# A graph layer's edge messages: sorted placement and one-hot sums instead of merged scatter-adds

## The chip, the core and the metric

The kernel runs on one core of a Trainium2 chip. The metric is the device time of one execution in microseconds; the lower the better. PE is the matrix engine, DVE the vector engine, ACT the scalar engine, POOL GpSimd and SP the engine that only issues DMAs.

## The reference

Two graph layers over N = 6250 nodes of D = 256 features and E = 106250 edges, sorted by `dst`. In the first layer `ei = src`, `ej = dst`:

```python
x_ = concatenate((h[ei], h[ej], d2))           # 106250 x 513
msg = silu(x_ @ mW1 + mb1)
msg = layer_norm(msg, ln_g, ln_b)
msg = silu(msg @ mW2 + mb2)
agg = segment_sum(msg, ei, num_segments=6250)  # summed by src, though the edges are sorted by dst
y = silu(concatenate((h, agg)) @ uW1 + ub1) @ uW2 + ub2
x1 = layernorm(h + (h + y))
```

The second layer gathers `x1[src]`, takes the mean over `dst`, multiplies by `W`, adds `b`, applies relu, adds `x1` and normalises. All of it is fp32.

## The kernel before

Nodes stand in 50 blocks of 125 (`NB`, `BLOCKS`), edges in 831 tiles of 128. A *visit* is one tile against one block of destinations; a tile that crosses a block's border is visited twice, so there are 880 visits (`VISITS`), worked in 220 quads of four (`QUADS`, `QT`).

*Start.* SP loads edges and weights and writes zeros over four tables `sums` in DRAM (lines 344 to 346). DVE and PE compute the visit tables: source, key, place in the block, weight, block.

*x stage* (`pq_step`, 50 steps). `p = x @ mW1[0:256] + mb1` goes to the DRAM table `p_tab`, `q = x @ mW1[256:512]` stays in SBUF as `big`, split into three bf16 parts.

*Edge loop* (`step_0` of each engine, 220 quads with a lead of two and a lag of two). POOL gathers 128 rows of `p_tab` per visit (`gather_0`, line 463). DVE makes a one-hot of the destination's place (`one_hot`), PE turns it (`hot_columns`), ACT copies it, and PE multiplies it with `big` (`expand`, 12 bf16 products). DVE adds both (`pre`, line 1142), ACT applies silu, DVE takes mean and variance (`norm`) and normalises (line 1175), PE transposes (`norm_columns`, line 623), ACT applies gain and offset (line 835), PE multiplies with `mW2` (`main`, lines 648 and 649), ACT applies silu (`message`, line 842). Equal sources within a tile are summed before they leave: PE spreads the keys (`keys`, line 603), ACT compares them (`compare`), DVE counts earlier equals (`count_before`, line 1185), PE sums (`sum_same`, line 613), ACT copies the sums (`total`, line 850), and all but the first of a group go to a trash row. POOL adds the four tiles into the four tables with an indirect DMA that adds (`add`, line 475) and waits for the add of the quad before. Each engine runs its part of a step in the written order; an instruction that waits holds back all behind it on its engine.

*Block stage 0* (`block_0`, 50 steps): sum of the four tables, two products, silu, residual, statistics; then `normalise_all` and the store of `x1_tab`.

*Second layer* (`step_1`, `aggregate`): POOL gathers 832 tiles of `x1_tab` (line 504), PE sums each visit by a one-hot (line 736), DVE adds it into `rows` (line 1343). *Block stage 1* (`block_1`): mean, product with `W`, bias, relu, residual (line 1263), statistics, normalisation, store of the output (line 391).

## Time and profile before

| | us |
|---|---|
| median of 3 runs (4505.2 to 4509.51) | 4505.33 |
| the profiled execution | 4502.81 |
| its span in the profile | 4501.0 |
| PE, DVE, ACT, POOL busy | 3243.5, 2756.3, 1602.6, 3096.8 |
| mean granted TensorE clock (share of full) | 0.942 |

The profile is one execution. Busy time counts instructions at work; idle time is put down to what released the engine. An indirect DMA on POOL is busy while its descriptors are made, and its data land later. The stages in it: start and tables to 98 us, x stage to about 213, edge loop to 3006 with its drain to 3060, block stage 0 to 3236, second layer to 4363, block stage 1 to the end.

### The profile page before, as it was taken

How to read it: one execution, taken by the hardware profiler on the slowest of the kernel's cores; microseconds unless marked ns; L12 is line 12 of the kernel's file. 1: busy time of each engine (PE TensorE's matmuls, PEld its weight loads, DVE VectorE, ACT ScalarE, POOL GpSimd, SP SyncE). 2: the span in 40 equal slices, each digit the busy share in tenths (PEclk: the TensorE clock that was granted, in tenths of full speed). 3: DMA queues.
4: the chain of work that ended last, by engine and by line, in shares of the span. 5: the costliest groups of instructions: out<-in, count | busy, mean ns of one | idle time of the engine just before them, and what ended most of it. 6: DMA issues, size and time to landing. Idle time of an engine off the chain costs nothing.

```text
span 4501.0 us, 80268 instructions
## 1 busy us (share of the span) xinstructions
PE 3243.5 (72%) x17469; PEld 2352.9 (52%) x17470; DVE 2756.3 (61%) x13402; ACT 1602.6 (36%) x2993; POOL 3096.8 (69%) x2666
## 2 busy tenths in 40 slices
PE   5877777777777777777777777767767777777774
PEld 2365555555555555555555555556534444444442
DVE  4576666666666666666666666656754454454566
ACT  0355555555555555555555555543200000000001
POOL 0068888888888888888888888872177777777720
PEclk8999999999999999999999999998888888888898
DMA  8345455555555555555555555565433333333313
GB/s 285 108 73 83 83 84 83 82 83 83 84 83 83 82 83 84 83 82 83 83 84 83 83 83 82 84 129 149 147 103 104 104 104 104 105 104 104 104 54 101
DMA packets 311718, 437.85 MB, mean 97 GB/s; under 512 B 49696, under 2 KB 256636, under 8 KB 311420
## 3 DMA queue, kind: packets, MB, share of 16 engines
q0 software_dynamic: 208896, 339.90, 39.4%
q1 hardware_dynamic: 102524, 95.40, 7.0%
q14 instruction: 285, 2.33, 0.2%
q8 instruction: 13, 0.21, 0.0%
HBM read 273.86 MB, written 161.01 MB: 97 GB/s over the span
## 4 chain that ended last, share of the span: by engine, by line
POOL 27%; issue 20%; DMA 19%; PE 16%; ACT 7%; DVE 5%; SPq 4%; DVEq 1%; POOLq 0%; ACTq 0%
POOL sum L475 13%; POOL arena L463 13%; PE ps L736 9%; DMA arena<-x_tab,esrc 9%; DMA arena<-p_tab,idx 8%; ACT arena L850 3%; PE ps L739 3%; ACT arena L835 2%; DVE arena L1142 2%; PE ps L690 2%; ACT arena L814 2%; DMA sum<-arena,sidx 2%; SPq L345 1%; POOL arena L504 1%; PE ps L708 1%
## 5 line engine op out<-in xcount | busy, mean ns | idle before, releaser
L475 POOL DMA_INDIRECT sum<-arena,sidx x880 | 1405.3, 1597 | 290.7 <-issue 226.2
L463 POOL DMA_INDIRECT arena<-p_tab,idx x880 | 862.7, 980 | 490.9 <-issue 259.3
L504 POOL DMA_INDIRECT arena<-x_tab,esrc x832 | 796.1, 957 | 305.1 <-issue 139.8
L648 PE MATMUL ps<-w,arena 128*128 128x256 f32 x3520 | 889.7, 385 | 153.1 <-ACT arena L850 152.9
L736 PE MATMUL ps<-arena 128*125 x1760 | 662.9, 465 | 341.8 <-DMA arena<-x_tab,esrc 302.5
L648 PEld LDWEIGHTS ps<-w,arena 128*128 128x128 f32 x3520 | 601.7, 191 | 309.0 <-issue 185.3
L736 PEld LDWEIGHTS ps<-arena 128*125 128x125 f32 x1760 | 379.5, 226 | 608.7 <-issue 522.4
L1343 DVE TENSOR_TENSOR arena<-ps,arena 125x257 f32 x880 | 374.8, 426 | 512.1 <-PE ps L736 478.5
L1142 DVE TENSOR_TENSOR arena<-ps,arena 128x512 f32<-128x512 f32 x440 | 283.3, 686 | 648.7 <-DMA arena<-p_tab,idx 634.4
L636 PE MATMUL ps<-arena 128*128 x2640 | 370.8, 283 | 316.6 <-DVE arena L1142 315.7
L814 ACT ACTIVATE arena<-arena 128x512 f32<-128x512 f32 x440 | 274.3, 624 | 761.2 <-DVE arena L1142 761.2
L636 PEld LDWEIGHTS ps<-arena 128*128 128x128 bf16 x2640 | 254.2, 96 | 476.8 <-issue 402.1
L902 ACT ACTIVATE arena<-ps 128x250 f32<-128x250 f32 x50 | 19.0, 382 | 1215.2 <-PE ps L758 1215.2
L623 PE MATMUL ps<-ident,arena 128*128 128x128 f32 x1760 | 243.2, 282 | 277.0 <-DVE arena L1175 277.0
L842 ACT ACTIVATE arena<-ps 128x1024 f32<-128x1024 f32 x220 | 225.4, 1025 | 559.1 <-PE ps L649 559.1
L613 PE MATMUL ps<-arena 128*128 128x256 f32 x1760 | 419.3, 381 | 1.6 <-ACT arena L842 1.2
L739 PE MATMUL ps<-identh 128*128 128x512 bf16 x880 | 397.6, 452 | 0.0
L623 PEld LDWEIGHTS ps<-ident,arena 128*128 128x128 f32 x1760 | 191.2, 142 | 314.5 <-DVE arena L1175 240.0
L613 PEld LDWEIGHTS ps<-arena 128*128 128x128 f32 x1760 | 319.4, 192 | 37.6 <-issue 2.8
L835 ACT ACTIVATE arena<-ps,gb 128x512 f32<-128x512 f32 x440 | 336.3, 764 | 3.3 <-PE ps L623 3.2
L1152 DVE BATCH_NORM_STATS2 bst<-arena 128x6 f32<-128x256 f32 x880 | 329.3, 416 | 3.3 <-ACT arena L814 3.1
L1175 DVE TENSOR_SCALAR arena<-arena,mom,nwt 128x256 f32<-128x256 f32 x880 | 311.2, 416 | 8.0
(177 smaller groups left out, 4677.3 us busy)
## 6 DMA issues: line engine op xcount, KB each, us to landing
sum<-zeros SPq DMA_DIRECT2D x4, 6400.0 KB
arena<-sum SPq DMA_DIRECT2D x200, 128.0 KB, 2.1
arena<-p_tab,idx POOLq DMA_INDIRECT x880
sum<-arena,sidx POOLq DMA_INDIRECT x880
arena<-x_tab,esrc POOLq DMA_INDIRECT x832, 2.7
arena<-x_tab SPq DMA_DIRECT2D x50, 128.0 KB, 2.0
pxin<-in_x_dram SPq DMA_DIRECT2D x50, 112.0 KB
p_tab<-prow SPq DMA_DIRECT2D x50, 112.0 KB
```

Source lines behind the costliest of these rows:

```text
L463: pool.indirect_dma_start(out=gat[:, par, u, 0:D], out_offset=None, in_=p_tab[:, :], in_offset=bass.IndirectOffsetOnAxis(ap=idx[:, par, u: ...
L475: pool.indirect_dma_start(out=sums[u][:, :], in_=tot[:, par, u, :], in_offset=None, out_offset=bass.IndirectOffsetOnAxis(ap=sidx[:, par, u ...
L504: pool.indirect_dma_start(out=ring[:, tile % RING, 0:D], out_offset=None, in_=x1_tab[:, :], in_offset=bass.IndirectOffsetOnAxis(ap=esrc[:, ...
L613: last = nc.tensor.matmul(ps[:, PM + u // 2, u % 2 * D:(u % 2 + 1) * D], same[:, par, u, :], msg[:, par, u, 0:D], start=True, stop=True)
L623: last = nc.tensor.transpose(ps[:, PZ + h, u * P:(u + 1) * P], act[:, par, u, h * P:(h + 1) * P], ident[:, :])
L636: last = nc.tensor.matmul(ps[:, PP + u // 2, u % 2 * D:(u % 2 + 1) * D], hott[:, par, u, :], big[:, bass.ds(blocks_[u], 1), i, :].rearrang ...
L648: nc.tensor.matmul(to, zt[:, par, h, u * P:(u + 1) * P], w2[:, h, :], start=h == 0, stop=False)
L736: nc.tensor.matmul(ps[0:NB, u, 0:CW], same1[:, par, u, :], ring[:, bass.ds(at[u], 1), :].rearrange("p a c -> p (a c)"), start=True, stop=T ...
L739: nc.tensor.matmul(ps[:, PK, :], identh[:, :], identh[:, :].unsqueeze(1).to_broadcast([P, QT, P]), start=True, stop=True)
L835: nc.scalar.activation(zt[:, par, h, :], ps[:, PZ + h, :], ACT.Identity, bias=gb[:, h, 1:2], scale=gb[:, h, 0:1]).then_inc(s["zev"], 1)
L1142: nc.vector.tensor_tensor(act[:, par, 2 * v:2 * v + 2, :], ps[:, PP + v, :].rearrange("p (u d) -> p u d", u=2), gat[:, par, 2 * v:2 * v + ...
L1343: nc.vector.tensor_tensor(row, ps[0:NB, u, 0:CW], row, ALU.add).then_inc(s["acc"], 1)
```

## The change

The message of every edge is written once, by a plain indirect DMA, into `msg_tab`, at its rank in the order by source block; nothing is summed on the way, and the four `sums` tables and their zeroing are gone. There are two tables: one for quads 0 to 107, one for 108 to 219. A row holds 256 features, the key and padding (`MW` = 264 words).

The rank comes from counts. Beside the x stage DVE marks each edge's source block (`bucket_hot`, 51 buckets) and PE counts the marks (`histogram`, two of 408 columns per block step, 110 in all). After it DVE sums the counts up and builds the tables of the visits (some 50 small operations, two PE products). In the loop PE ranks the edges of a quad (`rank`: one product with a triangle, four with ones) and DVE turns that into row numbers (`place`).

The sums: a tile of 256 consecutive rows is read back by SP (`load_messages`, one register read and one DMA of 270 KB), DVE makes two one-hots of it (`message_hot`), PE multiplies (`collect`, two fp32 products) and DVE adds the result to the block's rows (`message_sum`). The first table takes 270 visits, ten in every four quads from quad 112 to 219 (3, 2, 3, 2); the second 275, after the loop (`last_visits`), with two PSUM banks in turn and nothing beside them.

Also: `big` is fp32, so `expand` is one fp32 product per visit in place of three bf16 ones; the one-hot is made already turned, by one compare of 512 columns against places that SP loads (`place_rows`, two DMAs per quad), and the weight row by DMA; the normalisation of a message moves from DVE to ACT (`norm`, four instructions, behind `message`); block stage 0 reads its sums from `rows`; POOL clears `rows` for the second layer during block stage 0; in block stage 1 ACT scales by the count after the product, POOL adds the bias, and the last normalisation is shared out: 20 blocks on DVE, 20 on ACT, 10 on POOL. PE's block stages are written out without loops.

Core of the diff:

```diff
+MW = 264
+BUCKETS = BLOCKS + 1
+PART_QUADS = (108, QUADS - 108)
+PART_ROWS = tuple(n * QT * P for n in PART_QUADS)
+CROWS = 2 * P
+CTILES = tuple(n // CROWS for n in PART_ROWS)
+CVISITS = (270, 275)
+CFROM = (0, 270)
+CALL = 545
...
+    msg_tab = [nc.dram_tensor(f"msg_tab{i}", (PART_ROWS[i], MW), f32, kind="Internal").ap() for i in range(2)]
...
+        SHARE = ((0, 3), (3, 5), (5, 8), (8, 10))
+        SWITCH = PART_QUADS[0]
+        def message_loop(eng, step):
+            def shared(k_, first, nth):
+                return [(first + j, j, nth + j // CSLOTS) for j in range(*SHARE[k_])]
...
+            def place_rows(q, par):
+                if later(q, 2):
+                    sp.wait_ge(e[0]["qexp"], q - 1)
+                sp.dma_start(lrow[0:NB, par, :], loc_tab[:, bass.ds(q * (QT * P), QT * P)].to_broadcast([NB, QT * P]))\
+                    .then_inc(e[0][f"loc{par}"], 16)
+                sp.dma_start(hott[NB:NB + 1, par, :, :].rearrange("p u n -> p (u n)"),
+                             wgt_tab[:, bass.ds(q * (QT * P), QT * P)]).then_inc(e[0][f"wgt{par}"], 16)
...
+            def load_messages(v, slot, part):
+                if later(v, CSLOTS):
+                    sp.wait_ge(s_cagg, v - CSLOTS + 1)
+                sp.load([load_reg], crow0[:, bass.ds(v, 1)])
+                first = sp.snap(load_reg, min_val=0, max_val=PART_ROWS[part] - CROWS)
+                sp.dma_start(crow[:, slot, :, :].rearrange("p i c -> p (i c)"),
+                             msg_tab[part][bass.ds(first, CROWS), :].rearrange("(p i) c -> p (i c)", i=2))\
+                    .then_inc(s_cload[slot], 16)
...
-            def add(q, par):
-                pool.wait_ge(e[0]["tot"], q + 1)
+            def place_messages(q, par, part):
+                pool.wait_ge(e[0]["msg"], 2 * (q + 1))
                 pool.wait_ge(e[0]["sidx"], q + 1)
-                if later(q, 1):
-                    pool.wait_ge(e[0]["added"], q * (16 * QT))
                 pool.sem_inc(s_turn_pool, 1)
...
                 for u in range(QT):
                     pool.indirect_dma_start(
-                        out=sums[u][:, :], in_=tot[:, par, u, :], in_offset=None,
-                        out_offset=bass.IndirectOffsetOnAxis(ap=sidx[:, par, u:u + 1], axis=0),
-                        compute_op=ALU.add).then_inc(e[0]["added"], 16)
-            def step_0(q, par):
+                        out=msg_tab[part][:, :], in_=msg[:, par, u, :], in_offset=None,
+                        out_offset=bass.IndirectOffsetOnAxis(ap=sidx[:, par, u:u + 1], axis=0))\
+                        .then_inc(e[0][f"add{par}"], 16)
+            def step_0(q, par, group):
...
+            def rank(q, par):
+                pe.wait_ge(s["oh"], q + 1)
                 if later(q, 1):
-                    pe.wait_ge(s["hev"], q)
+                    pe.wait_ge(s["base"], q)
+                to = ps[:, PK, 0:(QT + 1) * BUCKETS]
+                nc.tensor.matmul(to, lowerh[:, :], oh[:, par, :, :].rearrange("p u b -> p (u b)"), start=True, stop=False)
                 for u in range(QT):
-                    last = nc.tensor.transpose(psh[:, u, :], hot[:, par, u, :], identh[:, :])
-                last.then_inc(s["hott"], 1)
-            def keys(q, par):
...
-                pe.wait_ge(s["hev"], q + 1)
+                pe.wait_ge(s["hott"], q + 1)
+                pe.wait_ge(s[f"wgt{par}"], half_count(q) * 16)
                 if later(q, 1):
                     pe.wait_ge(s["pre"], 2 * q)
                 for u in range(QT):
-                    for i in range(PARTS):
-                        last = nc.tensor.matmul(ps[:, PP + u // 2, u % 2 * D:(u % 2 + 1) * D], hott[:, par, u, :],
-                                                big[:, bass.ds(blocks_[u], 1), i, :].rearrange("p a d -> p (a d)"),
-                                                start=i == 0, stop=i == PARTS - 1)
+                    last = nc.tensor.matmul(ps[:, PP + u // 2, u % 2 * D:(u % 2 + 1) * D], hott[0:NB + 1, par, u, :],
+                                            big[0:NB + 1, bass.ds(blocks_[u], 1), :].rearrange("p a d -> p (a d)"),
+                                            start=True, stop=True)
                 last.then_inc(s["qexp"], 1)
...
+            def step_0(q, par, group):
                 if live(q + 1, QUADS):
                     of = visit_blocks(pe, q + 1, block_regs)
                 if live(q - 1, QUADS):
                     norm_columns(q - 1, 1 - par)
-                if live(q - 2, QUADS):
-                    sum_same(q - 2, par)
+                for visit in group[0:1]:
+                    collect(*visit, PC, 1)
                 if live(q + 1, QUADS):
                     expand(q + 1, 1 - par, of)
+                for visit in group[1:2]:
+                    collect(*visit, PC, 1)
                 if live(q, QUADS):
-                    keys(q, par)
+                    rank(q, par)
                 if live(q - 1, QUADS):
                     main(q - 1, 1 - par)
-                if live(q + 2, QUADS):
-                    hot_columns(q + 2, par)
+                for visit in group[2:3]:
+                    collect(*visit, PC, 1)
...
+            def collect(v, j, nth, bank, banks):
+                pe.wait_ge(s_chot, v + 1)
+                if later(v, banks):
+                    pe.wait_ge(s_cacc, v + 1 - banks)
+                for i in range(2):
+                    last = nc.tensor.matmul(ps[0:NB, bank, 0:D], chot[:, j % 2, i, :], crow[:, j % CSLOTS, i, 0:D],
+                                            start=i == 0, stop=i == 1)
+                last.then_inc(s_cagg, 1)
...
+            def norm(q, par):
+                ac.wait_ge(s["shift"], q + 1)
                 for u in range(QT):
-                    nc.scalar.activation(same[:, par, u, :], ps[:, PK, u * P:(u + 1) * P], ACT.Square,
-                                         bias=key[:, par, u:u + 1], scale=-1.0).then_inc(s["apart"], 1)
-                ac.wait_ge(s["apart"], QT * (q + 1))
...
                 if later(q, 2):
-                    ac.wait_ge(s["ded"], q - 1)
+                    ac.wait_ge(s[f"add{par}"], half_count(q - 2) * (16 * QT))
+                    ac.sem_inc(s_turn_act, 1)
+                nc.scalar.activation(msg[:, par, :, D], vkey[:, bass.ds(q * QT, QT)], ACT.Copy).then_inc(s["msg"], 1)
                 nc.scalar.activation(msg[:, par, :, 0:D],
                                      ps[:, PM:PM + 2, :].rearrange("p b (u d) -> p (b u) d", u=2), ACT.Silu)\
                     .then_inc(s["msg"], 1)
...
+            def bucket_hot(to, first, n):
+                return nc.vector.tensor_tensor(to, vsb[:, bass.ds(first, n)].unsqueeze(2).to_broadcast([P, n, BUCKETS]),
+                                               nodes[:, 0:BUCKETS].unsqueeze(1).to_broadcast([P, n, BUCKETS]),
+                                               ALU.is_equal)
...
+            def one_hot(q, par):
+                dve.wait_ge(s[f"loc{par}"], half_count(q) * 16)
                 if later(q, 2):
-                    dve.wait_ge(s["keyt"], q - 1)
-                    dve.wait_ge(s["sidx"], q - 1)
+                    dve.wait_ge(s["qexp"], q - 1)
                     dve.sem_inc(s_turn_dve, 1)
-                nc.vector.tensor_copy(key[:, par, :], vkey[:, bass.ds(q * QT, QT)])
...
                 dve.wait_ge(s["newt"], (q + 1) * NEWTON_OPS)
-                for u in range(QT):
-                    last = nc.vector.tensor_scalar(act[:, par, u, :], act[:, par, u, :], m[:, 4, u:u + 1],
-                                                   nwt[:, par, 3, u:u + 1], ALU.subtract, ALU.mult)
-                last.then_inc(s["norm"], 1)
...
-                    dve.wait_ge(s["same"], q + 1)
+                if later(q, 2):
+                    dve.wait_ge(s["norm"], q - 1)
+                nc.vector.scalar_tensor_tensor(out=shift[:, par, :], in0=m[:, 4], scalar=-1.0, in1=nwt[:, par, 3],
...
+            def place(q, par, part):
+                if part == 0:
+                    dve.wait_ge(s["rank"], q + 1)
                     if later(q, 1):
-                        dve.wait_ge(s["dup"], QT * q)
-                nc.vector.tensor_tensor_reduce(out=scr[:, u, :], in0=same[:, par, u, :], in1=lower[:, :],
-                                               scale=1.0, scalar=0.0, op0=ALU.mult, op1=ALU.add,
-                                               accum_out=dup[:, par, u:u + 1]).then_inc(s["dup"], 1)
...
+            def message_hot(v, j, nth):
+                dve.wait_ge(s_cload[j % CSLOTS], nth * 16 + 16)
+                if later(v, 2):
+                    dve.wait_ge(s_cagg, v - 1)
+                    dve.sem_inc(s_turn_dve, 1)
+                for i in range(2):
+                    last = nc.vector.tensor_scalar(chot[:, j % 2, i, :], nodes[:, :], cboff[:, bass.ds(v, 1)],
+                                                   crow[:, j % CSLOTS, i, D:D + 1], ALU.add, ALU.is_equal)
+                last.then_inc(s_chot, 1)
...
+            def message_sum(v, j, nth, row, bank):
+                if isinstance(v, int) and v in CFROM:
+                    message_hot(v, j, nth)
+                if not isinstance(v, int) or v + 1 not in (CFROM[1], CALL):
+                    message_hot(v + 1, j + 1, nth + (1 if j % CSLOTS == CSLOTS - 1 else 0))
+                dve.wait_ge(s_cagg, v + 1)
+                if later(v, 1):
+                    dve.wait_ge(s_cacc, v)
+                nc.vector.tensor_tensor(row, ps[0:NB, bank, 0:D], row, ALU.add).then_inc(s_cacc, 1)
...
```

## Rows read from the trace of the kernel before

**Rows 1.** Two stretches: busy PE, PEld, DVE, ACT, POOL, clock, DMA share, GB/s.
```profile
254.00:3006.00 2752.00, 2021.00 (x12977) 1585.38 (x12975) 1802.59 (x10589) 1442.48 (x2595) 2226.00 (x1727) 1.00 0.51 83
...
4363.00:4501.00 138.00, 67.68 (x300) 44.39 (x300) 94.32 (x272) 19.01 (x50) 0.00 (x0) 0.86 0.32 94
```

**Rows 2.** The chain of waits from 2000 to 2026 us, shares by line.
```profile
by line: issue 27.6%; POOL sum L475 24.3%; POOL arena L463 21.8%; DMA arena<-p_tab,idx 21.1%; ACT arena L850 3.6%; ACT arena L835 3.0%; DVE arena L1142 2.7%; ACT arena L814 2.5%; ACTq L819 0.1%; POOLq L460 0.1%; ACTq L813 0.1%; POOLq L472 0
```

**Rows 3.** Groups of instructions by line: busy us, mean ns, idle before.
```profile
L475 POOL DMA_INDIRECT sum<-arena,sidx x880 | 1405.3, 1597 | 290.7 <-issue 226.2 <-ACT arena L850 45.6 <-DVE sidx L1204 15.7
...
L463 POOL DMA_INDIRECT arena<-p_tab,idx x880 | 862.7, 980 | 490.9 <-issue 259.3 <-DVE idx L1114 223.8 <-DMA sum<-arena,sidx 7.9
...
L1175 DVE TENSOR_SCALAR arena<-arena,mom,nwt 128x256 f32<-128x256 f32 x880 | 311.2, 416 | 8.0
...
L1185 DVE CUSTOM_DVE_ANT_0 scr<-arena,lower 128x128 f32<-128x128 f32 x880 | 235.4, 286 | 0.0
...
L1130 DVE TENSOR_SCALAR arena<-nodes,loc 128x125 bf16<-128x125 bf16 x880 | 231.9, 278 | 0.1
...
L1020 DVE TENSOR_SCALAR arena<-arena,next_v 128x880 f32<-128x880 f32 x7 | 4.7, 676 | 13.4 <-PE ps L557 13.4
...
L1361 DVE TENSOR_SCALAR arena<-arena,cnt 125x256 f32 (+1 forms) x50 | 17.0, 341 | 2.7 <-issue 2.4 <-PE ps L758 0.3
```

**Rows 4.** Timeline of one edge step: start us, length us, engine, line.
```profile
2005.42 0.61 PE L603 MATMUL ps<-identh,keyh 128*128 128x128 bf16 x8
...
2006.49 1.15 ACT L824 ACTIVATE arena<-ps,key 128x128 f32<-128x128 f32 x4
...
2006.74 1.10 PE L648 MATMUL ps<-w,arena 128*128 128x256 f32 x4 [0.72 <-ACT arena L850]
...
2010.92 1.02 ACT L842 ACTIVATE arena<-ps 128x1024 f32<-128x1024 f32 x1 [2.53 <-PE ps L649]
...
2012.25 1.09 PE L623 MATMUL ps<-ident,arena 128*128 128x128 f32 x8 [1.15 <-DVE arena L1175]
...
2013.08 1.60 PEld L613 LDWEIGHTS ps<-arena 128*128 128x128 f32 x8
```

**Rows 5.** Single lines: count, ns min/median/max, first and last start us.
```profile
L463 POOL DMA_INDIRECT arena<-p_tab,idx x880: 942/982/1139, 215.6 to 3006.6; - x176
...
L475 POOL DMA_INDIRECT sum<-arena,sidx x880: 1555/1579/1712, 253.9 to 3053.6; - x176
...
L1142 DVE TENSOR_TENSOR arena<-ps,arena x440: 671/682/693, 230.7 to 3014.3; 128x512 f32<-128x512 f32 x147
...
L885 ACT ACTIVATE arena<-arena x50: 404/406/410, 3070.0 to 3226.3; 125x256 f32<-125x256 f32 x50
```

**Rows 6.** Register reads and a load on the SP queue, by line.
```profile
L318 SPq TENSOR_LOAD <-down_i x1: 1230/1230/1230, 88.4 to 88.4; - x1
...
L312 PEldq TENSOR_LOAD <-vblk x220: 327/332/495, 226.4 to 2989.3; - x110
...
L400 SPq DMA_DIRECT2D arena<-x_tab x50: 328/333/432, 4363.4 to 4463.5; - x50
...
DMA to landing us min/median/max: 1.9/2.0/3.1
```

**Rows 7.** Timeline of the start, as in rows 4.
```profile
91.01 0.28 DVE L913 CAST b2p<-b2f 128x256 bf16<-128x256 f32 x1
...
97.06 1.09 PE L572 MATMUL ps<-ident,pxin 125*128 125x125 f32 x4 [18.02 <-DMA pxin<-in_x_dram]
```

**Rows 8.** Chain at block stage 0; then single lines, as in rows 5.
```profile
3064.41 1.07 PE ps L682 x4
...
L504 POOL DMA_INDIRECT arena<-x_tab,esrc x832: 950/957/1041, 3267.6 to 4315.9; - x167
...
L1263 DVE SCALAR_TENSOR_TENSOR arena<-arena x50: 424/426/429, 4367.3 to 4465.7; 125x256 f32 x44, 125x256 f32<-125x256 f32 x6
...
L391 SPq DMA_DIRECT2D out_dram<-arena x10: 318/1812/4497, 4474.4 to 4492.7; - x10
```

## What the change does to the time: a forecast

> **What bounds the kernel now.** I read the busy table by stretch first [rows 1]. The edge loop (254 to 3006 us) is 2752 of 4501 us, so the case is decided there. In it PE is busy 73%, DVE 66%, ACT 52%, POOL 81%; the shares alone accuse nobody. The chain of waits over one step does: 24% scatter-add (L475), 22% gather (L463), 28% "issue", and 21% the landing of a gather [rows 2]. The "issue" is POOL's pause of 0.30 us after each indirect DMA. Put together: four scatter-adds at 1.597 us, four gathers at 0.980 us [rows 3] and eight pauses of 0.30 us are 12.71 us. DVE's first add of a quad (L1142) starts at 230.7 in the first and at 3014.3 in the last of 220 quads [rows 5]: 2783.6 / 219 = 12.71 us. POOL, the engine that builds the descriptors of the indirect DMAs, is the whole step; everything else waits.
>
> **The change part by part.**
>
> *POOL, edge loop.* It still issues eight indirect DMAs per quad, now four gathers and four plain writes of 1056-byte rows; no wait for the earlier scatter stays. The trace has no plain indirect write. It is bounded by the gather, 0.98 us, below and the scatter-add, 1.60 us, above [rows 3]; a row of 1056 instead of 1024 bytes is still one row per partition. I take 0.98: like the gather it moves each row once, while the scatter-add must also read what it adds to. Step of POOL: 8 x 0.98 + 8 x 0.30 = 10.3 us (12.7 at the other end). The Trainium skill, "DMA: Bandwidth & Descriptors", sections "SDMA does more than copy" and "SWDGE vs HWDGE vs iDMA", says that a DMA operation is one read and one write descriptor and that an add reduces two streams; by it a plain write costs POOL what a gather does. No row here shows it.
>
> *The ring through PE and ACT.* The change moves the normalisation from DVE (L1175, four of 416 ns [rows 3]) to ACT, and there it stands behind `message`, which waits for PE's `main`. So a new closed ring appears: ACT norm(q-1), PE norm_columns(q-1), expand(q+1), rank(q), main(q-1), ACT message(q-1), ACT norm(q). Its pieces: norm_columns 0.83 (PE starts L623 at 2012.25 and the next loads at 2013.08); expand, now four fp32 products, that is eight instructions like L613's, whose loads take 1.60: 1.75; rank, five bf16 products with 765 columns in all, against 0.61 for 1024 columns in L603: 0.45; main 4.18 (L648 starts 2006.74, ACT takes the result at 2010.92) [rows 4]. ACT: message 1.02 [rows 4] plus a four-element copy, 0.15. Four normalisations of 256 columns: four of 128 took 1.15 (L824) [rows 4], one of 256 takes 0.406 (L885) [rows 5]; about 0.4 each, 1.6. Two hand-overs of 0.05. Sum 10.1 us. Both limits are near 10.3 in the first half: I take 10.3. What leaves PE (sum_same, keys, hot_columns, two thirds of expand's instructions) and ACT (compare, total, hot_columns) is spent before this ring closes.
>
> *DVE.* It works 1802.6 us in 216.5 steps, 8.3 us a quad [rows 1]. Gone are L1175, 311 us over 220 quads, L1185 (counting), 235, and L1130 (one_hot), 232 [rows 3], 3.5 us a quad, and with their small companions some 4. New: one compare of 512 columns, two operations of 204 columns on PSUM or SBUF, a product, a reduction and a bucket compare, some 2 us. With the waits between dependent steps it stays at 7 to 8 us. This costs nothing while the ring and POOL stand at 10.3.
>
> *Second half.* In quads 112 to 219, 108 of them, every four carry ten visits of the first part. A `collect` is two fp32 products, four instructions at L613's pace: 0.87 us of PE. Two of them stand inside the ring: +1.74. In every second quad a third stands behind `main`; DVE's sum of it (hot rows and add, 0.9) comes before shift(q), and message hides all but about 0.5. Steps of 11.85 and 12.35 us, mean 12.1, above POOL's 10.3. Bounds: 10.3, if PE's visits fall into waits, and 13.0, if each third visit also costs DVE's turn.
>
> *Start.* The 26 MB of zero writes vanish; the x loads behind them kept PE idle for 18.0 us before 97.06 [rows 7]. But DVE only reaches b2's split at 91.0 [rows 7], and now converts the tables and makes ten bucket histograms first, so the x stage starts near 96. It ran from there to the first gather at 215.6 [rows 5] in about 2.35 us a block; two histograms of 408 columns per block make that 2.45 on PE, end 220. Then the prefix sums and visit tables, some 50 small DVE operations in chains, 12.5 us; nothing hides them. Four gathers and their landing add 8. First add of a quad at 241 instead of 230.7: +10 (0 to +25).
>
> *Tail of the second part.* 275 visits with nothing beside them, where before came only the drain and the reading of four tables. Per visit PE 0.87; DVE two compares of 125 and one add of 256, about 0.8 plus waits; a load of 270 KB; on SP a register read and a DMA issue. SP's one register read took 1.23 us, its loads 0.33 to issue and 2.0 to land [rows 6]. Lower bound 0.87 (PE), upper 1.23 + 0.33 = 1.56 (SP in series). PE's register reads in the loop take 0.33 [rows 6], so I take 1.2, near the lower end: 330 us. This is the price of the change.
>
> *Block stage 0.* No tables to add, x copy gone. PE's products set the pace before and still do: nothing gained. From L682's first transpose (3064.4) to the first gather of the second layer (3267.6) [rows 8]: 203 us.
>
> *Second layer.* Untouched, POOL-bound: 832 gathers from 3267.6 to 4315.9 [rows 8], and 1096 us to the last sum. The clearing of rows moves to POOL, beside block stage 0; its 11 us on DVE were not on the path (the gathers ran on), so nothing.
>
> *Block stage 1 and end.* L1263 starts from 4367.3 to 4465.7 [rows 8], 2.0 us a block, all DVE with three waits. The mean goes to ACT as a scale, the bias to POOL, and PE no longer waits for DVE: PE 1.15, DVE about 1.05 with its one wait, POOL 0.6 to 1.2; I take 1.35, -33 us. The last normalisation is spread over three engines, but the stores of the output run from 4474.4 to 4492.7 [rows 8] and then set the end: -3 at most, counted within -33.
>
> **Sum.** 241 + 111 x 10.3 (1143) + 108 x 12.1 (1307) = 2691, the last quad's first add. Its way through to a placed message, and the first load: 27 (DVE 7, ACT and PE 9, four writes 5, landings and hand-over 6): 2718. Tail 330: 3048. Block stage 0: 3251. Second layer: 4347. End 138 - 33 = 105: a span of 4452. The profiled run is 4502.81 for a span of 4501.0, so 4454; it lies 2.5 under the median of 4505.33, within the spread of the runs. Forecast 4454, 51 us or 1.1% less. The 333 us won on POOL (219 x 12.71 against 2450) are nearly all handed back by the tail.
>
> **Rivals.**
> - *A. The plain write costs what the scatter-add costs.* Then the step stays at 12.71: +333, 4787. For: both are indirect writes to DRAM, and the durations hardly vary (1555 to 1712 against 942 to 1139 [rows 5]), so the kind of operation sets them. Against: the add is the other difference. It decides above 1.15 us a write. 13%. This is the rival on the slow side, and also the case in which the change does not do what it says.
> - *B. Visits hide.* If collects fall into PE's waits, the second half also runs at POOL's 10.3: 108 x 1.8 = 194 less, 4260. Against: in the ring PE has no wait but ACT's 2.8 us, and only the third visit falls there. 7%.
> - *C. Visits cost more.* SP takes 1.56 a visit in the tail (+99) and DVE's turn of 0.9 comes into each step of the second half (+97): 4650. For: the register read of 1.23 [rows 6]. 18%.
> - *D. DVE stops POOL.* The new compare of 512 columns is of the quick kind: 880 columns take 676 ns and 256 take 341 [rows 3], so 512 about 0.48. If descriptors can't be built meanwhile, the first half's step is 10.8: +53, 4507, no change. Against: gathers stay within 942 to 1139 ns [rows 5] though DVE works two thirds of the time. 7%. The rule is the Trainium skill's, "SBUF — State Buffer", section "Who interferes with whom": a VectorE operation in a two-port mode locks GpSimd out for its whole length; by it the spread should be wider than this trace has it.
>
> **Chances.** Forecast 55%, with a range of its own of 4380 to 4530. What this kernel's measurement can tell from no change is about 0.2%, 9 us. Faster by more: 45 of the 55, B, and 2 of D: 0.54. Same: 5.5 and 3.5 of D: 0.09. Slower: A, C and the rest: 0.37. The range 4340 to 4680 leaves out A and B, 2 in 10.
>
> **What the profile should show.** The indirect write near 1.0 us and as many as the gathers; steps of 10.3 before quad 112 and of about 12.1 after it, with POOL idle there and ACT's normalisation as the releaser of PE; 275 visits of about 1.2 us with POOL idle; unchanged pace in the second layer; 1.35 us a block at the end. What would make it wrong: a write at 1.5 us, steps of the second half off by over 1 us (108 us in the sum), or visits at 1.5 (82 us).

## The result, and the profile after

The changed kernel takes 5009.27 us (median of 8 runs, 4998.11 to 5013.57) against 4506.64 us of the kernel before (8 runs): a ratio of 1.111, interval 1.1101 to 1.1125. The forecast was 4454 us, with 4680 as its upper end: wrong in sign and in size. The profiled execution took 4998.39 us, its span is 4996.6 us; the sums below go by it.

The place is found with four views. First the busy table by stretch, which answers to [rows 1]; the columns are those of [rows 1].

```profile
230.00:1640.00 1410.00, 1026.77 (x4445) 817.63 (x4443) 780.90 (x3702) 604.21 (x1085) 851.23 (x871) 0.79 0.30 93
1640.00:3080.00 1440.00, 1102.89 (x5328) 900.29 (x5329) 973.00 (x4345) 591.84 (x1054) 832.21 (x842) 0.90 0.45 136
```

POOL, 81% busy before, is at 60 and 58%: it is no longer the bound. The third number from the end has changed: TensorE's granted clock is 0.79 in the first half of the edge loop and 0.90 in the second, where it was 1.00 before. Then the single lines, which answer to [rows 5]: duration min/median/max, first and last start.

```profile
L572 POOL DMA_INDIRECT arena<-p_tab,idx x880: 942/963/1195, 228.3 to 3129.1; - x176
L582 POOL DMA_INDIRECT msg_tab<-arena,sidx x880: 967/984/1172, 256.9 to 3175.9; - x176
L1346 DVE TENSOR_TENSOR arena<-ps,arena x440: 626/682/694, 235.7 to 3146.4; 128x512 f32<-128x512 f32 x147
```

The plain indirect write costs 984 ns (median), about what a gather does and not the 1.58 us of the scatter-add [rows 5]. So the saving is real. But the step, taken from the first adds of the quads, is (3146.4 - 235.7) / 219 = 13.29 us. Third, one step: TensorE and then ScalarE, from 1213 us (start, length, the idle time before it and its releaser).

```profile
1213.09 1.97 PE L749 MATMUL ps<-ident,arena 128*128 128x128 f32 x8 [3.54 <-ACT arena L955]
1214.86 3.62 PE L762 MATMUL ps<-arena 126*128 x8
1218.27 0.42 PE L736 MATMUL ps<-arena,lowerh 128*128 128x255 bf16 x1
1218.48 0.64 PE L738 MATMUL ps<-arena,ones 128*128 128x204 bf16 x4
1218.94 1.24 PE L774 MATMUL ps<-w,arena 128*128 128x256 f32 x4
...
1220.12 1.03 PE L774 MATMUL ps<-w,arena 128*128 128x256 f32 x4
...
1226.68 1.54 PE L749 MATMUL ps<-ident,arena 128*128 128x128 f32 x6 [3.46 <-ACT arena L955]
```
```profile
1223.55 0.21 ACT L972 ACTIVATE arena<-vkey 128x4 f32 x1 [7.26 <-PE ps L775]
1223.66 1.01 ACT L973 ACTIVATE arena<-ps 128x1024 f32<-128x1024 f32 x1
1224.57 2.06 ACT L955 ACTIVATE arena<-arena,shift,nwt 128x256 f32<-128x256 f32 x4
```

This is the ring that the forecast drew: columns (L749), expansion (L762), rank (L736, L738), main product (L774), then on ScalarE the message (L973) and behind it the normalisation (L955), and columns again. It takes 13.6 us here instead of 10.1; the mean step of the first half is 13.0. Where TensorE comes out of its idle piece of 3.5 us, its first work is slow: eight transposes take 1.97 us where they took 1.09 before [rows 4], and the expansion is 3.6 us long. The main product, later in the same step, is back at 1.03 us for four instructions. Last, the busy table of the same step shows the clock with it:

```profile
1213.09:1214.60 1.51, 1.51 (x7) 1.51 (x8) 0.86 (x3) 0.67 (x2) 1.11 (x2) 0.50 0.25 90
1214.60:1218.00 3.40, 3.40 (x11) 2.73 (x10) 2.18 (x13) 1.69 (x3) 2.19 (x3) 0.50 0.33 119
...
1219.00:1223.00 4.00, 4.00 (x22) 3.16 (x20) 3.25 (x14) 0.00 (x0) 2.79 (x3) 0.97 0.46 131
```

Columns and expansion run at a granted clock of 0.50, the main product, but for its start, at 0.97.

### The profile page after: what moved, and what is told of

Its sections match the earlier page's. It is cut to its first block, busy times and chain, and to the rows that moved or that the text cites. A ratio compares the mean times of both kernels' runs of the same rounds, so it can differ in the third digit from the quotient of the medians.

```text
span 4996.6 us, 78162 instructions
## 1 busy us (share of the span) xinstructions
PE 3697.0 (74%) x15597; PEld 2726.7 (55%) x15598; DVE 2916.4 (58%) x11562; ACT 1379.0 (28%) x2573; POOL 2585.9 (52%) x2725
## 4 chain that ended last, share of the span: by engine, by line
PE 62%; DMA 11%; ACT 10%; issue 9%; DVE 4%; DVEq 2%; POOL 1%; SPq 1%; ACTq 1%; POOLq 0%
PE ps L774 16%; PE ps L762 10%; ACT arena L955 8%; PE ps L881 8%; PE ps L802 8%; DMA arena<-x_tab,esrc 8%; PE ps L749 7%; PE ps L884 2%; PE ps L775 2%; PE ps L711 2%; PE ps L832 2%; DMA arena<-msg_tab 2%; PE ps L738 1%; DMA arena<-x_tab 1%; DVEq L1469 1%
## 5 line engine op out<-in xcount | busy, mean ns | idle before, releaser
L582 POOL DMA_INDIRECT msg_tab<-arena,sidx x880 | 865.8, 984 | 887.6 <-ACT arena L973 655.6
L749 PE MATMUL ps<-ident,arena 128*128 128x128 f32 x1760 | 386.6, 391 | 727.7 <-ACT arena L955 727.7
L774 PE MATMUL ps<-w,arena 128*128 128x256 f32 x3520 | 894.6, 387 | 0.9 <-ACT arena L964 0.9
L749 PEld LDWEIGHTS ps<-ident,arena 128*128 128x128 f32 x1760 | 307.2, 203 | 813.2 <-ACT arena L955 613.7
L802 PE MATMUL ps<-arena 128*125 128x256 f32 x2180 | 643.5, 431 | 120.5 <-DVE arena L1461 90.7
L881 PEld LDWEIGHTS ps<-arena 128*125 128x125 f32 x1760 | 377.5, 224 | 606.4 <-issue 520.2
L774 PEld LDWEIGHTS ps<-w,arena 128*128 128x128 f32 x3520 | 608.3, 193 | 125.0 <-ACT arena L964 1.3
L762 PE MATMUL ps<-arena 126*128 x1760 | 584.1, 491 | 8.8 <-DVE arena L1346 5.7
L802 PEld LDWEIGHTS ps<-arena 128*125 128x125 f32 x2180 | 433.1, 215 | 275.0 <-issue 108.3
L762 PEld LDWEIGHTS ps<-arena 126*128 126x128 f32 x1760 | 438.6, 256 | 94.4 <-issue 10.0
L955 ACT ACTIVATE arena<-arena,shift,nwt 128x256 f32<-128x256 f32 x880 | 454.2, 589 | 10.1 <-DVE shift L1380 5.7
L1461 DVE TENSOR_SCALAR arena<-nodes,cboff,arena 128x125 f32<-128x125 bf16 x1090 | 338.1, 358 | 118.2 <-issue 45.6
L1481 DVE TENSOR_TENSOR arena<-ps,arena 125x256 f32 x545 | 229.9, 422 | 158.7 <-PE ps L802 155.9
```

The costliest lines, as they stand in the source:

```text
L582: pool.indirect_dma_start(out=msg_tab[part][:, :], in_=msg[:, par, u, :], in_offset=None, out_offset=bass.IndirectOffsetOnAxis(ap=sidx[:, ...
L749: last = nc.tensor.transpose(ps[:, PZ + h, u * P:(u + 1) * P], act[:, par, u, h * P:(h + 1) * P], ident[:, :])
L762: last = nc.tensor.matmul(ps[:, PP + u // 2, u % 2 * D:(u % 2 + 1) * D], hott[0:NB + 1, par, u, :], big[0:NB + 1, bass.ds(blocks_[u], 1), ...
L774: nc.tensor.matmul(to, zt[:, par, h, u * P:(u + 1) * P], w2[:, h, :], start=h == 0, stop=False)
L802: last = nc.tensor.matmul(ps[0:NB, bank, 0:D], chot[:, j % 2, i, :], crow[:, j % CSLOTS, i, 0:D], start=i == 0, stop=i == 1)
L881: nc.tensor.matmul(ps[0:NB, u, 0:CW], same1[:, par, u, :], ring[:, bass.ds(at[u], 1), :].rearrange("p a c -> p (a c)"), start=True, stop=T ...
```

## Experiments

Each run is one timed execution beside the kernel before on the same chip, unless rounds are named. "Step" is the time per quad from GpSimd's count of writes in a stretch: 430 to 1430 us lies in the first half, 1800 to 2400 in the second (308 writes in the first 1000 us of the changed kernel: 77 quads, 13.0 us; 175 in the 600 us: 13.7; one write more or less moves the second by 0.07).

**a_swap: only ScalarE's order.**

```diff
-                if live(q - 1, QUADS):
-                    message(q - 1, 1 - par)
                 if live(q, QUADS):
                     norm(q, par)
+                if live(q - 1, QUADS):
+                    message(q - 1, 1 - par)
```

> The changed kernel with one change of order: in a step of the first stage ScalarE issues the four normalising activations of quad q before the message of quad q-1. Nothing is added or left out. Theory R (the step is a ring: TensorE's columns, expansion, rank and main product, then ScalarE's message, then its normalisation, then TensorE's columns again): with the swap the normalisation waits for VectorE's shift only, TensorE no longer stands idle for 3.5 us in one piece, the granted clock in 230 to 1640 us rises from 0.79 towards 1.00, and the first-half step falls from 12.9 us to the queue's own 10.3, 108 times 2.6 = 281 us less; steps with three visits keep a ring through the third sum, so the second half falls by only 70 to 180. Time 4550 to 4660. Theory W (TensorE's own new work, or a clock that falls for another reason, sets the step): step and time stay, 4950 to 5030. Theory V (VectorE's chain from silu to shift sets the step): first half between 11.5 and 12.5 us, time 4850 to 4950.

Measured: 4602.02 us, 407 less than the changed kernel. Groups of GpSimd's instructions (busy us, mean ns, idle before) in 430 to 1430 us, first of the changed kernel, then of a_swap:

```profile
L582 POOL DMA_INDIRECT msg_tab<-arena,sidx x308 | 303.2, 984 | 290.5 <-ACT arena L973 208.9 <-issue 81.3 <-DVE idx L1328 0.3
```
```profile
L582 POOL DMA_INDIRECT msg_tab<-arena,sidx x388 | 385.3, 993 | 125.1 <-issue 107.3 <-ACT arena L973 10.3 <-DVE idx L1328 7.6
```

388 writes in 1000 us are 97 quads, 10.3 us each: the step that the forecast had worked out for GpSimd, 8 x 0.98 + 8 x 0.30. Its wait for the message has gone from 208.9 to 10.3 us. The clock is 0.94 in both halves. Theory R holds; W and V fall. The second half is at 12.7 us (189 writes).

**a_swap_third: the third visit's sum out of the moments' chain.**

```diff
-                    if i in (2, 7, 15) and len(group) > (2, 7, 15).index(i):
+                    if i in (2, 7) and len(group) > (2, 7).index(i):
...
                     norm(q, par, beside)
+                    for at in range(2, len(group)):
+                        message_sum(*group[at], to[at], PC)
```

> The swap of the run before, and in VectorE's step the third visit's sum is moved from inside the moments' chain to behind the shift, so that the normalisation of a three-visit quad does not wait for a visit that TensorE makes after its main product. Nothing is left out. Theory R: the second half loses its ring too, and its mean step falls from 13.7 to 10.5 to 11.5 us: against the run before another 60 to 200 us less, time 4400 to 4560. Theory W: no difference to the changed kernel, 4950 to 5030. Theory V: VectorE's work in the second half (8.7 us busy per step) plus its waits is the bound and the move gives under 30 us.

Measured: 4502.27 us, 100 less than a_swap and the same as the kernel before beside it (4501.31). The time is inside the range expected; the second-half step is 11.8 us (204 writes), 0.3 above the 10.5 to 11.5 expected. In the changed kernel VectorE's sum of the third visit, and the shift behind it, wait for TensorE's product, which stands after the main product:

```profile
2326.42 0.42 DVE L1481 TENSOR_TENSOR arena<-ps,arena 125x256 f32 x1 [1.59 <-PE ps L802]
2326.76 0.15 DVE L1380 SCALAR_TENSOR_TENSOR shift<-mom,nwt 128x4 f32<-128x4 f32 x1
```

So in each second quad the ring closes over VectorE too, and the swap alone can't open it there.

**a_fill: the ring left as it is, the idle piece filled.**

```diff
+                if not group and live(q, QUADS) and live(q - 1, QUADS):
+                    for _ in range(12):
+                        nc.tensor.matmul(ps[:, PC, :], identh[:, :], identh[:, :].unsqueeze(1).to_broadcast([P, QT, P]),
+                                         start=True, stop=True)
```

> The changed kernel, in its own order, with 12 products of 512 columns of constants put on TensorE at the end of each step of the first half (none in the second half), into a bank that is not read then; they add work only. Theory C (it is the one long idle piece of TensorE per step that brings its clock down, and the low clock makes the ring long): the granted clock in 230 to 1640 us goes from 0.79 to 0.95 or more, the columns fall from 1.55 to about 0.83 us and the expansion from 3.2 to about 1.8, and the step from 12.9 to 10.5 to 11.2 us: 4770 to 4850. If the clock falls for another reason (the 4-byte weights of the expansion, say), the clock stays at 0.79, the 12 products take 2.6 to 5.1 us that the idle piece of 3.5 us hides only in part, and the time is 5009 to 5180.

Measured: 4750.81 us, 258 less, by work that is added and used for nothing, and 19 us under the range expected. The changed kernel's busy table, then its TensorE groups in 430 to 1430 us:

```profile
430.00:1430.00 1000.00, 734.02 (x3151) 585.01 (x3152) 550.28 (x2617) 426.78 (x767) 601.08 (x615) 0.78 0.29 92
1800.00:2400.00 600.00, 460.05 (x2237) 376.52 (x2236) 404.29 (x1813) 246.68 (x440) 346.31 (x351) 0.90 0.45 137
```
```profile
L774 PE MATMUL ps<-w,arena 128*128 128x256 f32 x1228 | 313.3, 388 | 0.0
L762 PE MATMUL ps<-arena 126*128 x616 | 260.1, 598 | 0.0
L749 PE MATMUL ps<-ident,arena 128*128 128x128 f32 x616 | 139.4, 400 | 267.9 <-ACT arena L955 267.9
```

and the same groups for a_fill:

```profile
L774 PE MATMUL ps<-w,arena 128*128 128x256 f32 x1504 | 379.3, 385 | 0.0
...
L762 PE MATMUL ps<-arena 126*128 x752 | 178.3, 379 | 0.3 <-DVE arena L1350 0.2
L749 PE MATMUL ps<-ident,arena 128*128 128x128 f32 x752 | 102.8, 280 | 82.9 <-ACT arena L959 82.9
```

and the busy table of a_fill, whose stretches are those of the first table above:

```profile
230.00:1640.00 1410.00, 1252.36 (x6671) 910.28 (x6671) 952.44 (x4444) 706.23 (x1267) 994.17 (x1017) 0.98 0.37 116
1640.00:3080.00 1440.00, 1083.79 (x5125) 870.23 (x5125) 939.82 (x4127) 525.97 (x935) 734.67 (x744) 0.90 0.49 142
```

The clock is 0.98 where the products are and 0.90 where they aren't. The expansion goes from 598 to 379 ns an instruction, the columns from 400 to 280, the main product stays. The step is 10.6 us (376 writes), with ScalarE's order unchanged. TensorE still waits for the normalisation, but 82.9 us in the 1000 and not 267.9. The clock is what made the ring of 10.1 to 10.6 one of 13.0 us.

**a_fill_all: the fill in both halves.** The edit is a_fill's without `not group`, into another bank (PZ, free at that point).

> The changed kernel in its own order, with the 12 products of constants of run a_fill put at the end of TensorE's step in both halves. Theory C (the low clock lengthens the ring in the second half too, where the granted clock was 0.90): the clock there goes to 0.97 or more and the second-half step falls from 13.65 us to 12.1 to 12.8, 112 times 0.9 to 1.5: 100 to 170 us less than a_fill's 4751, 4580 to 4650. If the second half is set by the visits themselves and not by the clock, 4735 to 4770; if the 12 products don't fit beside the third visit's product, they lengthen the ring and the time is above 4770.

Measured: 4656.36 us, 94 less than a_fill. The busy table of a_fill_all:

```profile
430.00:1430.00 1000.00, 916.76 (x4982) 654.37 (x4981) 680.90 (x3197) 523.01 (x941) 733.72 (x753) 1.00 0.36 113
1800.00:2400.00 600.00, 566.69 (x2944) 406.36 (x2943) 427.29 (x1936) 262.40 (x467) 370.83 (x373) 1.00 0.50 146
```

With the clock at 1.00 in both stretches the steps are 10.6 and 12.9 us; the changed kernel's second half stood at 13.7. The total is 6 us above the range expected, and the second-half step 0.1 above its slow end. So of the 1.6 us by which the second half missed its forecast of 12.1, the clock is 0.8; the other 0.8 is the ring itself, longer than worked out.

**a_dve_norm: the normalisation back on VectorE, ScalarE's order kept.** The four activations L955 and the shift go, and VectorE has its four operations again:

```diff
+                for u in range(QT):
+                    last = nc.vector.tensor_scalar(act[:, par, u, :], act[:, par, u, :], m[:, 4, u:u + 1],
+                                                   nwt[:, par, 3, u:u + 1], ALU.subtract, ALU.mult)
+                last.then_inc(s["norm"], 1)
```

> The changed kernel in its own order, with the normalisation of a quad back on VectorE as in the kernel before (four TENSOR_SCALARs of about 0.35 us; ScalarE's four activations of 2.06 us in all and the shift go). Nothing is left out. Theory R: the link of the ring that counts is the normalisation queued on ScalarE behind the message, so this breaks the ring as the swap did: first-half step 10.3 to 10.7 us and clock 0.94 or more; VectorE has 1.3 us more per step and becomes the bound of the second half at 12.5 to 13.2 us. Time 4580 to 4700. Theory W (TensorE's work): 4950 to 5030. Theory V (VectorE's chain): slower than now, over 5030.

Measured: 4604.36 us, steps of 10.4 us (384 writes) and 12.4 us (193), the clock at 0.93 and 0.96, the first a little under the 0.94 expected. The second way of opening the ring gives what the first gave, though it adds 1.4 us of VectorE's work to every step (816.5 us busy in 96 steps against 550.3 in 77).

**b_plain: the kernel before, its scatter-adds as plain writes.** It leaves out the adding.

```diff
-                        out_offset=bass.IndirectOffsetOnAxis(ap=sidx[:, par, u:u + 1], axis=0),
-                        compute_op=ALU.add).then_inc(e[0]["added"], 16)
+                        out_offset=bass.IndirectOffsetOnAxis(ap=sidx[:, par, u:u + 1], axis=0)).then_inc(e[0]["added"], 16)
```

> The kernel before with the four scatters of each quad as plain indirect writes: the adding in memory is left out, everything else stays. Theory P (the queue of GpSimd is the whole step of the kernel before): each of 876 scatters falls from 1.597 to about 0.98 us, the step from 12.71 to 10.3 us, and the time from 4505 to about 3970. If TensorE's or VectorE's work or the wait for the last scatter's landing would bound the step soon after, it falls by less, to 4100 to 4450; if the price is the row write itself, it stays at 4505.

Measured: 3960.74 us. The single lines:

```profile
L475 POOL DMA_INDIRECT sum<-arena,sidx x880: 967/989/1102, 254.0 to 2518.3; - x176
L1141 DVE TENSOR_TENSOR arena<-ps,arena x440: 674/682/693, 229.5 to 2489.7; 128x512 f32<-128x512 f32 x147
```

(2489.7 - 229.5) / 219 = 10.32 us. In the kernel before, the operation alone is worth 541 us: its other engines fit under 10.3 us as they stand, with the clock at 1.00. The changed kernel has the cheap operation too, and gives its worth back to the ring and to the 402 us of sums behind the loop (3192.8 to 3594.4).

**t_fixed_rows: the tail without register loads.** On a_swap_third, in the last 275 visits the sums go to one of ten fixed rows; that they go to the row of their own block is left out.

```diff
-                for visit, row in zip(group, visit_rows(group)):
-                    message_sum(*visit, row, (PK, PC)[visit[1] % 2])
+                for visit in group:
+                    message_sum(*visit, rows[0:NB, visit[1] % 10, 0:D], (PK, PC)[visit[1] % 2])
```

> a_swap_third, where the 275 last visits add their sums to one of ten fixed rows and VectorE doesn't load ten row numbers into registers before each ten visits: it leaves out that the sums go to the row of their own block. Theory T (the tail's excess over 1.2 us a visit is the wait of 3.0 us for ten registers, during which nothing else runs): 27 times 2.5 to 3 us, and a little by the clock behind it, 70 to 100 us less, 4400 to 4432, the tail at 1.10 to 1.20 us a visit. If the landing of the loads is what is late (rival L), the waits move to the transfer and the time is 4480 to 4505.

Measured: 4423.09 us, 79 less. The waits of a_swap_third in its tail, 2720 to 3080 us (total us, times, longest), and its timeline at one group of ten visits:

```profile
PE ps L802 <- DVE arena L1464: 78.7, 112, 3.2
...
DVE arena L1464 <- issue: 38.3, 18, 3.0
...
DVE arena L1464 <- DMA arena<-msg_tab: 6.5, 21, 0.5
```
```profile
2904.43 0.60 DVE L1464 TENSOR_SCALAR arena<-nodes,cboff,arena 128x125 f32<-128x125 bf16 x2 [2.98 <-issue]
...
2905.17 5.40 PE L802 MATMUL ps<-arena 128*125 128x256 f32 x16 [2.90 <-DVE arena L1464]
```

VectorE stands for 2.98 us while it loads ten row numbers, and TensorE stands for 2.90 of them. From the last first add to the last sum the run takes 370.9 us, a_swap_third 445.1: 74 us over 27 groups, 2.7 us each. Theory T holds. The landings are no more than 6.5 us of VectorE's waits.

**t_pool_hot: GpSimd builds the tail's one-hots.** On a_swap_third; the same two operations as VectorE's L1464, issued by `nc.gpsimd`.

> a_swap_third, where GpSimd, idle in the tail, builds the one-hots of the 275 last visits in place of VectorE; VectorE keeps the register loads and the sums. Nothing is left out. Theory T: VectorE's stall of 3 us then lies beside two visits of TensorE and is caught up at 0.42 us a sum, so 27 times about 2 us and the one-hots' part of the chain go, 40 to 80 us less, 4422 to 4462. Rival L (landings): 4480 to 4505. If GpSimd takes over 1.1 us for the two one-hots of a visit, it becomes the bound and the time is above 4502.

Measured: 4542.21 us, 40 more, the third of the outcomes named. GpSimd's line:

```profile
L601 POOL TENSOR_SCALAR arena<-nodes,cboff,arena x550: 795/824/873, 2697.4 to 3138.6; 128x125 f32<-128x125 bf16 x184
```

Two of these, at the pace of the timeline 1.57 us a visit, are more than TensorE's 1.13 (its four products of a visit in the same timeline), and GpSimd became the bound. VectorE now waits for TensorE alone, so its stall is covered, but by something longer. The move says nothing for or against T.

**s_hot_early, s_one_op, s_tail: what is left to win.** s_hot_early takes the first visit's one-hot ahead of the four statistics, where VectorE waits for silu; s_one_op makes the pair of one-hots one operation; s_tail loads the row numbers five at a time, with the next one-hot ahead of the load. Each is made on the one before, the first on a_swap_third.

```diff
+                    if i == 0 and group:
+                        message_hots(*group[0])
```
```diff
-                for i in range(2):
-                    last = nc.vector.tensor_scalar(chot[:, j % 2, i, :], nodes[:, :], cboff[:, bass.ds(v, 1)],
-                                                   crow[:, j % CSLOTS, i, D:D + 1], ALU.add, ALU.is_equal)
+                nc.vector.scalar_tensor_tensor(out=chot[:, j % 2, :, :], in0=nodes[:, :].unsqueeze(1).to_broadcast([P, 2, NB]),
+                                               scalar=cboff[:, bass.ds(v, 1)],
+                                               in1=crow[:, j % CSLOTS, :, D:D + 1].to_broadcast([P, 2, NB]),
+                                               op0=ALU.add, op1=ALU.is_equal).then_inc(s_chot, 1)
```
```diff
+                for half in (group[0:5], group[5:10]):
+                    if half:
+                        message_hots(*half[0])
+                    for n, (visit, row) in enumerate(zip(half, visit_rows(half))):
+                        message_sum(*visit, row, (PK, PC)[visit[1] % 2], n > 0)
```

> a_swap_third, with the one-hot of the first visit of a second-half step taken from behind the four statistics to before them, where VectorE waits 1.5 us for ScalarE's silu. Theory R2 (with the ring gone, VectorE's chain from the sum of the halves to the shift sets the second-half step of 11.76 us): the one-hot's 0.6 to 0.75 us leave the chain in 102 steps, 55 to 80 us less, 4420 to 4450. If the step is set elsewhere (queue, clock, ring): 4495 to 4510.

> s_hot_early, with the two one-hot TENSOR_SCALARs of a visit (0.60 us the pair) put into one operation of two tensors and a scalar over 250 columns. Theory R2 (VectorE's chain sets the second-half step and takes part in the tail): the operation costs 0.36 us as the one of 204 to 256 columns do, 0.24 us less per visit, 102 steps times 0.5 us and 275 tail visits times 0.1 to 0.24: 60 to 120 us less than 4451, 4330 to 4390. If the one operation costs as much as the two, 4445 to 4460.

> s_one_op, with the tail's row numbers loaded five at a time and the next visit's one-hot built ahead of the load, so that TensorE has two visits (2.2 us) while VectorE waits for five registers (1.5 us). Theory T: the tail goes from 1.3 to 1.4 us a visit to TensorE's own 1.13 to 1.2, 40 to 70 us less than s_one_op, 4270 to 4340, 0.948 to 0.963 of the kernel before. Rival L (landings of the loads are late once the stall is gone): under 20 us less.

Measured: 4451.07 us (51 less, just outside the 55 to 80 expected; the second-half step 11.5 us by 208 writes), 4410.66 us (40 less, where 60 to 120 were expected), and 4382.23 us (28 less; median of 5 runs). The one operation of s_one_op costs more than was expected, a median of 478 ns instead of 360:

```profile
L1465 DVE SCALAR_TENSOR_TENSOR arena<-nodes,cboff,arena x545: 466/478/530, 1382.2 to 3004.2; 128x250 f32<-128x250 bf16 x182
```

and s_tail's end, from the last first add to the last sum, takes 396.8 us against s_one_op's 426.7 and t_fixed_rows' 370.9: part of the stall is still there. The three times lie 1, 21 and 42 us above the ranges expected. s_tail beats both kernels: its ratio to the kernel before is 0.9731, interval 0.9717 to 0.9744.

## Why the forecast was wrong, point by point

- *GpSimd's price, 0.98 us a write and 10.3 us a step:* right. 984 ns in the changed kernel, 10.3 us in a_swap and in b_plain. With it rival A fell. The Trainium skill's rule that a plain operation is one read and one write descriptor ("DMA: Bandwidth & Descriptors", "SWDGE vs HWDGE vs iDMA") agrees with the 984 beside the gather's 963 ns.
- *The ring:* found, with its members in the right order; this was the step that failed, by its size. Its TensorE terms, the expansion above all, were taken from durations of a kernel whose clock was 1.00 [rows 1, 4], and in this ring what follows the pause runs at 0.50. Term by term, forecast against 1213 us: columns 0.83 against 1.55 (1213.09 to 1214.64, where the first of the expansion's loads begins), expansion 1.75 against 3.6, rank 0.45 against 0.7, main 4.18 against 4.6, message 1.17 against 1.0, normalisation 1.6 against 2.1. TensorE's terms are 3.2 us too small, ScalarE's 0.3. (The step shown is 0.6 us longer than the mean of the half.) a_fill shows the first as the clock's: with the idle filled and nothing else changed, the columns of a step at 1208 us take 0.83 and the expansion 1.84, nearly as forecast, and the mean step is 10.6. In the sum that is 111 x (12.95 - 10.3) = 294 us.
- *What was missing in the reasoning:* the forecast wrote down that the ring leaves TensorE idle for ScalarE's 2.8 us in one piece, in rival B, and used it only as room for visits. In the kernel before, TensorE's pauses were 1.15 and 0.72 us [rows 4] (the longest of 430 to 1430 us was 2.1) and the granted clock 1.00 [rows 1]; a piece of 3.5 us in every step was outside what its rows had shown, and no case of the forecast had another clock.
- *The first half at "10.3, both limits near":* where two limits lie 0.2 us apart, the ring was the worse bet: it runs through six pieces of work on two engines, and every piece that is longer than thought adds to the step in full. a_swap, which adds work to no engine, took 2.7 us a step away.
- *Second half, 12.1 us:* 13.7. The clock's part is 0.8 (a_fill_all 12.9), the rest ScalarE's 0.3 and the visits, which no run measured apart. The 13.0 and 13.7 of the two stretches, fitted to the 2910.7 us between the first and the last first add, are 12.95 and 13.64: 108 x 1.54 = 166 us.
- *The normalisation on ScalarE, 4 x 0.4:* 589 ns each, not 406; the four overlap and take 2.06 us, not 1.6. The row taken, L885 [rows 5], was a silu of 256 columns without a bias or scale per partition, which this one has; whether that is the reason was not tested.
- *Tail, 1.2 us a visit:* (3594.4 - 3192.8) / 275 = 1.46, 72 us more. The bound of 1.56 covered it, but by the wrong engine. SP's register read costs 0.27 us, not the 1.23 of [rows 6], so rival C's reason fell; VectorE's ten row numbers before ten visits were left out of the sum, though the code has them and [rows 6] priced TensorE's four at 0.33. Without them it is 1.21 (t_fixed_rows, 2689.8 to 3021.2 us).
- *Drain and first load, 27 us:* 46. From the last first add at 3146.4 to the end of the main product at 3170.0 are 23.6 us where 16 were forecast, with a granted clock of 0.66 in the last 10 of them; then 6.3 us from the last write's end to the load's issue, and 9.0 to the first one-hot made of it.

```profile
3175.91 0.97 POOL L582 DMA_INDIRECT msg_tab<-arena,sidx  x1 [0.30 <-issue]
3183.14 17.18 SPq L469 DMA_DIRECT2D arena<-msg_tab  x9
3192.09 0.60 DVE L1461 TENSOR_SCALAR arena<-nodes,cboff,arena 128x125 f32<-128x125 bf16 x2 [34.74 <-DMA arena<-msg_tab]
```

- *Start, block stage 0, second layer, end:* 235.7 against 241; 3594.4 to 3794.3, 200 against 203; 1092 against 1096; 111 against 105. Right within 6 us each; the last blocks went at 1.45 us each, not 1.35.
- *Rival D:* nothing of its size. In a_swap, where GpSimd is the bound and VectorE makes 97 compares of 512 columns in 1000 us, gathers and writes average 966 and 993 ns. In the changed kernel the first gather of a quad takes 1.04 us where it overlaps the compare (62 of 77 in 430 to 1430 us) and 0.99 where it doesn't. By the Trainium skill ("SBUF — State Buffer", "Who interferes with whom") a VectorE operation in a two-port mode holds the ports that GpSimd shares for its whole length, if it is issued first. Whether this compare runs in such a mode no run shows; what they can show of the rule is those 0.04 us, not the 0.5 a step of the rival.

The sum of the differences: 4452 - 5 + 294 + 166 + 19 + 72 - 3 - 4 + 6 = 4997, against a span of 4996.6. The rise is in the ring (460 of 545 us), and most of the ring's is the clock: the two fills take 258 and 94 us away.

What stays open: in a_swap and the runs made on it the clock of both stretches is 0.94 to 0.99, not 1.00, and TensorE still pauses for 2.3 us in the mean step of the first (a_swap, at most 3.0); what is lost there was not measured apart. In a_dve_norm the clock is 0.93 though the pauses are shorter in the mean (127.3 us in 84 and 94.1 in 67, but up to 3.7). No run changes the length of the pause alone, so how long it has to be is open. A tail with more than five slots for the loads was not tried.

## What to carry to other kernels

When an engine stops being the bound, look for the closed ring that takes its place, and ask of each link which engine's queue it stands in: an operation that is put behind a wait for another engine's result joins two chains, and the order of two calls on one engine was worth 407 us here. Sum such a ring with the durations that its own pauses allow: if it leaves TensorE idle in one piece longer than the trace of the old kernel has, work out the sum with the first products after it at the lower clock too, and put that case among the rivals. A group of register loads stops an engine for as long as they take, and whoever waits for it: count them on every engine, not only on those that issue DMAs.

## What the runs showed of the hardware

- The granted clock fell, to 0.78 in 430 to 1430 us, in a kernel whose TensorE was 73% busy, as before, but idle for 3.5 us in one piece per step; it was 1.00 with 12 more products in the piece, at 92% busy, and 0.94 in a_swap, with the ring open and pauses of 2.3 us in the mean. In the kernel before, also 73% busy, with pauses of up to 2.1 us, it was 0.99 in the same stretch. After the long pause the first work runs at 0.50, the lower of the two levels (1.2 GHz): eight transposes 1.97 us instead of 1.09.
- An indirect write costs GpSimd 984 ns for 128 rows of 1056 bytes, a scatter-add 1.6 us [rows 3], a gather 0.96 (medians of the changed kernel but for the scatter-add).
- GpSimd needs 824 ns for a compare of 128x125 that VectorE does in 0.3 (t_pool_hot, a_swap_third); on VectorE the two of a visit in one operation take 478 ns instead of 600 (s_one_op).
- A load of ten registers stops VectorE for 3.0 us (a_swap_third at 2904 us); one on SP takes 0.27 (545 of them in the changed kernel).
